# A mixture-of-experts layer whose results are weighted in the PSUM copy and scatter-added into x in memory

## The diff under test

Routing weights are computed ahead of the first block and stored to `w_rows`; a copy of x is stored to `x_rows`, with three tiles of spare rows for the rows past an expert's count, and the rows of the core's own tiles are also stored to `y_rows`. For each whole block GpSimd gathers the weights, one for each row; ScalarE scales by them as it copies out of PSUM (short blocks are scaled on GpSimd), and the scatter adds into `x_rows`. At the end the sums are loaded into `x_sb`. VectorE's two multiply-adds for each of the first layer's tiles are gone; the second layer keeps them.

```diff
-            def load_pairs(m):
+            def load_sums():
+                results_out(0)
+                tiles = x_rows[0:TOK, :].rearrange("(t p) d -> p t d", p=P)
+                for n in range(TT // PER):
+                    pair_of = slice(n * PER, (n + 1) * PER)
+                    sp.dma_start(x_sb[:, pair_of, :], tiles[:, pair_of, :]).then_inc(sum_in[n], 16)
+                load_gu(V_ITEM)
...
+            def store_x():
+                tiles = x_rows.rearrange("(t p) d -> t p d", p=P)
+                for t in range(TT + 3):
+                    sp.wait_ge(x_in[t % TT // PER], 16)
+                    sp.dma_start(tiles[t], x_sb[:, t % TT, :]).then_inc(x_out, 16)
+                own = y_rows.rearrange("(c t p) d -> c p t d", c=CHOSEN, p=P)
+                for c in range(CHOSEN):
+                    sp.dma_start(own[c, :, 0:QT, :], x_sb[:, 0:QT, :]).then_inc(x_out, 16)
+
+            def store_weights():
+                sp.wait_ge(weights_ready, 1)
+                for c in range(CHOSEN):
+                    sp.dma_start(w_rows.rearrange("(c t p) w -> c p (t w)", c=CHOSEN, p=P)[c], pair_weight[:, :, c],
+                                 allow_slow_non_contiguous=True).then_inc(w_out, 16)
...
             load_gu(1)
             load_dn(1)
+            store_x()
+            store_weights()
...
+            def add_rows(row, of, done):
+                nc.gpsimd.indirect_dma_start(
+                    out=x_rows, out_offset=bass.IndirectOffsetOnAxis(ap=row, axis=0), in_=of, in_offset=None,
+                    compute_op=ALU.add).then_inc(done, 16)
+
+            def added_of_expert(e):
+                for k in range(2):
+                    pool.wait_ge(y_out[blocks.slot[0, e, k]], 16 * blocks.uses[0, e, k])
+                pool.wait_ge(short_out, 16 * (e + 1))
+
+            def add(b):
+                _, e, k = b
+                pool.wait_ge(y_copied, blocks.n[b])
+                if k == 0:
+                    if e:
+                        added_of_expert(e - 1)
+                    else:
+                        pool.wait_ge(x_out, 16 * (TT + 3 + CHOSEN))
+                add_rows(add_row[:, e, k:k + 1], y_sb[:, blocks.slot[b], :], y_out[blocks.slot[b]])
...
+            def add_short(b):
+                _, e, k = b
                 pool.wait_ge(short_moved, 16 * SHORT_PARTS * (e + 1))
+                pool.wait_ge(short_weight_in[e % 2], 16 * (e // 2 + 1))
+                nc.gpsimd.tensor_scalar(y_short[:, e % 2, :], y_short[:, e % 2, :], short_weight[:, e % 2:e % 2 + 1], None,
+                                        ALU.mult).then_inc(short_weighted, 1)
+                pool.wait_ge(short_weighted, e + 1)
+                add_rows(add_row[0:SHORT, e, k:k + 1], y_short[:, e % 2, :], short_out)
...  in GpSimd's start(m), behind the gather of block i + 3
+                    if m == 0 and i < len(blocks.plain[0]):
+                        if i == 0:
+                            pool.wait_ge(w_out, 16 * CHOSEN)
+                        gather_weight(blocks.plain[0][i])
...  in ScalarE's back_y(b)
+                if b[0] == 0 and not blocks.short(b):
+                    act.wait_ge(weight_in[slot], 16 * blocks.uses[b])
+                    nc.scalar.activation(y_sb[:, slot, :], ps[:, Y_BANK, :], ACT.Identity,
+                                         scale=own_weight[:, slot:slot + 1]).then_inc(y_copied, 1)
+                    return
...  in VectorE's route(m)
                 list_rows(m, FIRST_LISTS[m] - 1)
                 if m == 0:
+                    weights(0)
                     split_gu(0)
...  in VectorE's part of the attention
             for n in range(TT // PER):
-                for t in range(n * PER, (n + 1) * PER):
-                    combine(0, t).then_inc(x_added, 1)
                 if n == 1:
                     for u in tiles(0, 1):
                         unit(u)
-                dve.wait_ge(x_added, (n + 1) * PER)
+                dve.wait_ge(sum_in[n], 16)
                 variance(slice(n * PER, (n + 1) * PER))
```

More of the change, by code:

```diff
@@ L44 @@
 SHORT = 32
-IDENT, IOTA, ROW, TILE_ROW, SLOT_ROW, PICK, CONSTS = 0, 128, 256, 257, 265, 273, 281
+IDENT, IOTA, ROW, TILE_ROW, SLOT_ROW, PICK, SPARE, CONSTS = 0, 128, 256, 257, 265, 273, 281, 289
 class Blocks:
@@ L108, in __init__, with macaron_block @@
         self.y_full, self.y_copied, self.y_out = sem("y_full"), sem("y_copied"), sem("y_out")
-def macaron_block(nc, x, w_gu, w_dn, w_router, w_attn, b_out, consts, key_blocks, h_rows, y_rows, out):
+        self.weight_in = sem("weight_in")
+def macaron_block(nc, x, w_gu, w_dn, w_router, w_attn, b_out, consts, key_blocks, h_rows, x_rows, w_rows, y_rows, out):
     TOK, D = x.shape
@@ L332, in macaron_block @@
             not_used = sb(moe, "not_used", [P, 1])
-            not_far = sb(moe, "not_far", [P, 1])
             first_place = sb(moe, "first_place", [P, QT, 1])
@@ L337, in macaron_block @@
             beyond_row = sb(moe, "beyond_row", [P, NE], U32)
+            add_row = sb(moe, "add_row", [P, NE, KBMAX], U32)
+            past_row = sb(moe, "past_row", [P, NE, KBMAX])
+            marked = sb(moe, "marked", [P, KBMAX])
+            is_beyond = sb(moe, "is_beyond", [P, 2])
+            own_weight = sb(moe, "own_weight", [P, 3])
+            short_weight = sb(moe, "short_weight", [SHORT, 2])
         with ExitStack() as att:
@@ L373, in macaron_block @@
         pair_in = [sem(f"pair_in{n}") for n in range(2)]
+        x_out, w_out = sem("x_out"), sem("w_out")
+        weight_in, short_weight_in = [sem(f"weight_in{n}") for n in range(2)], [sem(f"short_weight_in{n}") for n in range(2)]
+        short_weighted = sem("short_weighted")
+        sum_in = [sem(f"sum_in{n}") for n in range(TT // PER)]
         stack_in = [sem(f"stack_in{n}") for n in range(GROUPS)]
@@ L399, in macaron_block @@
         rows_lo, acts_done, acts_lo = sem("rows_lo"), sem("acts_done"), sem("acts_lo")
-        x_added = sem("x_added")
+        x_added, weights_ready = sem("x_added"), sem("weights_ready")
         below_ready, neg_max_ready, outT_ready = sem("below_ready"), sem("neg_max_ready"), sem("outT_ready")
@@ L575, in load_dn, with results_out @@
                 sp.dma_start(dn_raw[:, j % 2, :], w_dn[j % NE]).then_inc(dn_in[j % 2], 16)
-            def load_pairs(m):
+            def results_out(m):
                 for slot in range(2):
@@ L581, in load_pairs @@
                 sp.wait_ge(short_out, 16 * NE)
+            def load_sums():
[5 more added lines that the diff above has]
+                load_gu(V_ITEM)
+            def load_pairs():
+                results_out(1)
+                sp.wait_ge(x_added, QT)
                 tiles = y_rows.rearrange("(c t p) d -> t p c d", c=CHOSEN, p=P)
[L583 to L587, removed]
+                for t in range(QT):
                     sp.dma_start(pair[:, t % 2, :, :], tiles[t]).then_inc(pair_in[t % 2], 16)
-                    if m == 0 and t == 1:
-                        load_gu(V_ITEM)
+            def store_x():
[11 more added lines that the diff above has]
+                                 allow_slow_non_contiguous=True).then_inc(w_out, 16)
             def store_h(m):
@@ L652, in _ @@
             load_dn(1)
+            store_x()
+            store_weights()
             run_blocks(sp, 0, lambda plain: None, start(0), lambda i, before: None, sweep(0))
-            load_pairs(0)
+            load_sums()
             def stack_keys(g):
@@ L698, in _ @@
             run_blocks(sp, 1, lambda plain: None, start(1), lambda i, before: None, sweep(1))
-            load_pairs(1)
+            load_pairs()
             out_tiles = out.rearrange("(t p) d -> p t d", p=P)
             for t in range(QT):
-                sp.wait_ge(x_added, TT + QT + t + 1)
+                sp.wait_ge(x_added, QT + t + 1)
                 sp.dma_start(out_tiles[:, t, :], x_sb[:, t, :]).then_inc(out_done, 16)
@@ L719, in gather, with gather_weight @@
                 ).then_inc(rows_in[slot], 16)
+            def gather_weight(b):
+                m, e, k = b
+                short = blocks.short(b)
+                to = short_weight[:, e % 2:e % 2 + 1] if short else own_weight[:, blocks.slot[b]:blocks.slot[b] + 1]
+                nc.gpsimd.indirect_dma_start(
+                    out=to, out_offset=None, in_=w_rows,
+                    in_offset=bass.IndirectOffsetOnAxis(ap=result_row[0:SHORT if short else P, e, k:k + 1], axis=0)
+                ).then_inc(short_weight_in[e % 2] if short else weight_in[blocks.slot[b]], 16)
+            def add_rows(row, of, done):
+                nc.gpsimd.indirect_dma_start(
+                    out=x_rows, out_offset=bass.IndirectOffsetOnAxis(ap=row, axis=0), in_=of, in_offset=None,
[13 more added lines that the diff above has]
+                add_rows(add_row[:, e, k:k + 1], y_sb[:, blocks.slot[b], :], y_out[blocks.slot[b]])
             def scatter(b):
@@ L729, in scatter @@
                 ).then_inc(y_out[slot], 16)
```

(81 more changed lines are left out.)

## The computation

```python
x = x + 0.5 * ffn(layernorm(x))      # first layer: 8 experts, top 2, H = 352
x = x + attention(layernorm(x))      # 16 heads of 32
x = x + 0.5 * ffn(layernorm(x))      # same weights again

def ffn(h):                          # h: tokens x 512
    vals, idx = lax.top_k(softmax(h @ router_w.T), 2)
    vals = vals / vals.sum(axis=-1, keepdims=True)
    combine = zeros((T, E)).at[arange(T)[:, None], idx].add(vals)
    for e in experts:
        gate, up = split(h @ gate_up[e].T, 2)
        y = silu(gate) * up @ down[e].T
        out = out + combine[:, e][:, None] * y
    return out
```

## The kernel as it stood

| | |
|---|---|
| time, median of 3 runs | 499.7 us (497.59 to 512.43) |
| profiled execution | 497.93 us, span of its slowest core 496.1 us |
| busy share of the span | PE 81%, DVE 66%, ACT 44%, POOL 27% |
| granted TensorE clock, mean of the core | 0.931 |
| DMA | 71.69 MB, mean 145 GB/s |

### Its profile

One profiled execution on the slowest core, in us unless ns is written; L12 is line 12 of the kernel. 1 busy time (PEld: TensorE's weight loads), 2 busy tenths in 40 slices (PEclk: granted clock), 3 DMA queues, 4 the chain that ended last, 5 costly groups with the idle time before them and its releaser, 6 DMA issues.

```text
span 496.1 us, 7916 instructions; the slowest of 8 cores (491.3 to 496.1 us)
## 1 busy us (share of the span) xinstructions
PE 400.0 (81%) x2892; PEld 312.6 (63%) x2892; DVE 325.6 (66%) x711; ACT 219.1 (44%) x350; POOL 132.5 (27%) x137
## 2 busy tenths in 40 slices
PE   4717999999988985367899997998778686798984
PEld 4415787887877874356687654655444476787872
DVE  3887674654653632599455177694878754999977
ACT  1823453453443542135314434435247323776850
POOL 0014143343342312015010034142343601445320
PEclk9956999999999999569899999998899977898999
DMA  7973565565475214738346205008300510699832
GB/s 212 321 205 113 175 199 199 149 200 207 146 204 182 70 44 138 220 122 165 85 96 180 65 2 117 12 6 212 155 3 15 219 44 18 181 289 308 295 103 106
DMA packets 21762, 71.69 MB, mean 145 GB/s; under 512 B 4390, under 2 KB 7078, under 8 KB 19152
## 3 DMA queue, kind: packets, MB, share of 16 engines
q1 hardware_dynamic: 17504, 59.43, 39.7%
q0 software_dynamic: 4208, 11.63, 8.0%
HBM read 54.17 MB, written 9.44 MB: 128 GB/s over the span
## 4 chain that ended last, share of the span: by engine, by line
PE 48%; DVE 27%; DMA 9%; issue 7%; ACT 5%; POOL 3%; SPq 0%; DVEq 0%; POOLq 0%; ACTq 0%
PE ps L1577 29%; DMA pair<-y_rows 4%; DVE gu_lo L1094 4%; PE ps L1890 3%; PE ps L1862 3%; DMA rows<-h_rows,token_row 3%; DVE block_max L1451 2%; PE ps L1716 2%; PE ps L1668 2%; POOL x_sb L820 2%; DVE x_sb L1397 2%; DMA x_sb<-x 2%; DVE stats L1120 1%; PE ps L1870 1%; PE ps L1902 1%
## 5 line engine op out<-in xcount | busy, mean ns | idle before, releaser
L1094 DVE TENSOR_TENSOR gu_lo<-gu_raw,gu_hi 128x704 fp32r<-128x704 f32 (+1 forms) x69 | 66.2, 992 | 19.4 <-ACT gu_hi L838 18.8
L838 ACT ACTIVATE gu_hi<-gu_raw 128x704 fp32r<-128x704 f32 (+1 forms) x80 | 56.4, 755 | 3.2 <-issue 3.2
L716 POOL DMA_INDIRECT rows<-h_rows,token_row x31 | 35.8, 1156 | 78.4 <-DVE result_row L1231 63.4
L726 POOL DMA_INDIRECT y_rows<-y_sb,result_row x22 | 22.9, 1041 | 121.3 <-ACT y_sb L921 108.3
L921 ACT ACTIVATE y_sb<-ps 128x512 f32<-128x512 f32 (+1 forms) x32 | 16.6, 517 | 78.6 <-PE ps L1577 60.6
L820 POOL TENSOR_TENSOR x_sb<-x_sb,bias 128x256 f32<-128x256 f32 x28 | 22.5, 803 | 99.3 <-DVE bias L1494 98.4
L1058 ACT ACTIVATE pair<-ps 128x1024 f32<-128x1024 f32 x32 | 32.7, 1024 | 34.9 <-PE ps L1902 34.5
L1451 DVE TENSOR_REDUCE block_max<-ps 128x4 f32<-128x512 f32 x64 | 41.8, 686 | 7.6 <-PE ps L1862 7.2
L1577 PE MATMUL ps<-gu_hi,rowsT_hi 128*128 128x352 f32 x192 | 44.1, 352 | 0.9 <-issue 0.9
L1577 PE MATMUL ps<-gu_hi,rowsT_lo 128*128 128x352 f32 x192 | 39.1, 326 | 0.0
L1577 PE MATMUL ps<-gu_lo,rowsT_hi 128*128 128x352 f32 x192 | 39.1, 326 | 0.0
(11 more groups left out here) (177 smaller groups left out, 809.0 us busy)
## 6 DMA issues: line engine op xcount, KB each, us to landing
gu_raw<-w_gu SPq DMA_DIRECT2D x16, 1408.0 KB
dn_raw<-w_dn SPq DMA_DIRECT2D x16, 768.0 KB
pair<-y_rows SPq DMA_DIRECT2D x10, 512.0 KB, 4.3
gu_raw<-w_attn SPq DMA_DIRECT2D x4, 1024.0 KB
kst<-kT_hi SPq DMA_DIRECT2D x24, 128.0 KB, 2.4
x_sb<-x SPq DMA_DIRECT2D x4, 512.0 KB, 8.4
h_rows<-h_sb SPq DMA_DIRECT2D x6, 256.0 KB, 7.7
kst<-kT_lo SPq DMA_DIRECT2D x12, 128.0 KB, 2.4
```

The costliest lines, as they stand in the source:

```text
L716: nc.gpsimd.indirect_dma_start(out=rows[0:rows_of_block, slot, :], out_offset=None, in_=h_rows, in_offset=bass.IndirectOffsetOnAxis(ap=tok ...
L838: nc.scalar.activation(gu_hi[:, j % 2, cols], gu_raw[place][:, cols], ACT.Copy).then_inc(gu_hi_done, 1)
L1094: v.tensor_tensor(gu_lo[:, j % 2, cols], gu_raw[raw_place(j)[0]][:, cols], gu_hi[:, j % 2, cols].bitcast(F32), ALU.subtract).then_inc(gu_l ...
```

## Measured

The kernel now needs 5.2% more time.

The changed kernel took 526.62 us (median of 4 runs, 520.55 to 527.83); the kernel before took 506.06 us beside it (497.59 to 512.49). The ratio is 1.052, with a 95% interval of 1.034 to 1.070: slower. In some executions of most kernels here, the cores of a die or of both are granted a lower clock (0.78 to 0.89 instead of some 0.93) and take longer, so the ratios are those of the fast executions and not those of the medians. The forecast was 499 us, from 488 to 511, with the highest chance on no difference. In the profiled execution (520.55 us) the cores end apart, which they did not before (491.3 to 496.1 us): cores 0 to 3 after 503.9 to 512.1 us, cores 4 to 7 after 515.8 to 518.8 us.

What follows compares the result with a forecast made beforehand. TensorE was taken to bound the first layer's expert blocks, VectorE some 30 us behind them. Gain 7 to 8 us, cost 6 to 9: 499.7 less 7.5 plus 7 gives 499 us, 8 times in 10 between 488 and 511.

Steps and rivals of the forecast that it cites:

- VectorE sets the pace behind the first layer, and 7 to 8 us come back there.: Behind the first layer's expert blocks: VectorE sets the pace for about 30 us; removing sixteen multiply-adds gains 7 to 8 us.
- The adding scatter may land later, but no second wait follows.: Behind the first layer's last result: the adding scatter may land later than 4 us, but sums come without a second wait.
- The weights cost VectorE 2.5 us ahead of the first split.: Ahead of the first block: some nine small VectorE operations, estimated 2.5 us, stand before the 3.29 us first split.
- Stores of x make the first rows 3 us later.: At the start: about 3.8 MB of stores of x share the engines with the first gathers, estimated 3 us later landing.
- One to three us of waiting for the weights.: At the start: GpSimd or ScalarE waits 1 to 3 us for the 2,048 four-byte weights.
- its strongest way to fail: At the start: weight stores last 15 us longer than estimated, GpSimd holds back later rows, TensorE idles; about 512 us.
- Small gathers and slower adds are hidden behind TensorE in the later blocks, give or take 1 us.: In the later blocks: 16 small gathers and slower additions are hidden behind TensorE, give or take 1 us.

## Looking back

### Why the prediction was wrong

The forecast was 499 us, no difference. The kernel became 5.2% slower (526.62 us; ratio 1.052, 1.034 to 1.070).

**The main cause is the way of the routing weights through memory and GpSimd: one store of 2,048 four-byte pieces with a wait for it, 24 gathers, and eight multiplications.** With all of that left out and the rest of the change kept, the cores ended after 494.6 us in the mean, against 493.4 us for the kernel before and 515.7 us for the changed kernel with its two sequences swapped. All three ran on one chip, and the means are over the cores whose granted clock was above 0.9. Two parts of it were shown one at a time. With the same weights stored as 128 pieces of 64 bytes, the first whole scatter came 9 us earlier (65.8 instead of 75.0 us), and the ratio fell to 1.030. With the eight multiplications alone left out, the expert loop of cores 4 to 7 fell from 152.1 to 142.9 us. On cores 0 to 3 that changed nothing clear (139.8 and 139.2 us).

Stretches below are means over the profiled execution: up to the first scatter of a whole block, from there to the last one in the first layer (the expert loop), and from there to the end (the tail). Point by point:

- *VectorE sets the pace behind the first layer, and 7 to 8 us come back there.* Right, and a little more: from the last scatter to the end the cores took 290.3 us in the mean instead of 299.4, which is 9.0 us. TensorE went from 23.21 us busy in 33 us (core 0) to 28.41 us (core 7), and its granted clock from 0.81 to 0.94.
- *The adding scatter may land later, but no second wait follows.* Right: 4.79 us to landing at that place and 5.08 for the first sums, against 4.13 and 7.15.
- *The weights cost VectorE 2.5 us ahead of the first split.* Hidden. They took 1.7 us (35.58 to 37.27 us on core 7), and the split behind them ended at 40.61 us, before the first rows were used at 42.96 us.
- *Stores of x make the first rows 3 us later.* The right mechanism, mis-sized. They were used 7 us later in the mean (45.0 instead of 38.0 us), and the kernel with only the stores of x and the adds had its first whole scatter 5.5 us later than before. With the weights stored ahead of x, the first rows came at 37.5 us.
- *One to three us of waiting for the weights.* **This step failed first.** GpSimd waited 16.6 us on core 7, since the weights landed 19.2 to 23.9 us after issue. A gather of rows stood behind this wait in GpSimd's order, so TensorE waited too. The first whole scatter came 15.2 us late instead of some 7. The prediction had named this as its strongest way to fail, with 15 us more of waiting and an end at about 512 us. But it put only 1 to 3 us into its sum, with nothing measured behind that size. Storing the weights ahead of x did not help (ratio 1.060): the small pieces still took 16.4 to 19.7 us to land.
- *Small gathers and slower adds are hidden behind TensorE in the later blocks, give or take 1 us.* **This step failed as well**, by 11.4 us in the mean and by 16 us on cores 4 to 7, and the prediction had not named it at all as a way to fail. It counted 16 gathers of weights where the kernel has 24, left out the eight multiplications on GpSimd, and did not lay GpSimd's work of one expert out in order. Every expert now has a burst: the add of a block, the multiplication, the short add, a gather, a weight gather, the next add, and four more gathers, about 15 us in one piece on core 7 (95.41 to 110.3 us) out of 22. Before, it was two pieces of about 4 us out of 18.7. Writing instead of adding took 5 us off on cores 0 to 3 (135.7 against 141.1 us) and nothing on the others, where the loop was longer with it (160.2 against 151.6 us).

Without the weights' way, the rest of the sum held: 5.5 us for the stores of x and 2.7 us in the loop, less 7 us in the tail, leave 1.2 us.

GpSimd's work for one expert on core 7, in the kernel before:

```profile
79.01 1.00 POOL L726 DMA_INDIRECT y_rows<-y_sb,result_row  x1 [7.81 <-ACT y_sb L921]
80.36 0.96 POOL L734 DMA_INDIRECT y_rows<-pair,result_row  x1 [0.34 <-issue]
81.59 0.90 POOL L716 DMA_INDIRECT rows<-h_rows,token_row  x1 [0.27 <-issue]
85.64 1.01 POOL L726 DMA_INDIRECT y_rows<-y_sb,result_row  x1 [3.15 <-ACT y_sb L921]
86.92 1.72 POOL L716 DMA_INDIRECT rows<-h_rows,token_row  x1 [0.27 <-issue]
88.90 0.97 POOL L716 DMA_INDIRECT rows<-h_rows,token_row  x1 [0.27 <-issue]
```

And in the changed kernel. After the first add, nothing but the short add waits for data; each line waits for the one above:

```profile
95.41 1.62 POOL L770 DMA_INDIRECT x_rows<-y_sb,add_row  x1 [6.20 <-ACT y_sb L1010]
96.50 2.41 POOL L804 TENSOR_SCALAR pair<-pair,short_weight 32x512 f32<-32x512 f32 x1
99.20 1.39 POOL L770 DMA_INDIRECT x_rows<-pair,add_row  x1 [0.28 <-POOL pair L804]
100.85 0.94 POOL L753 DMA_INDIRECT rows<-h_rows,token_row  x1 [0.27 <-issue]
...
103.22 2.14 POOL L770 DMA_INDIRECT x_rows<-y_sb,add_row  x1 [0.27 <-issue]
105.63 1.01 POOL L753 DMA_INDIRECT rows<-h_rows,token_row  x1 [0.27 <-issue]
```

What stays open: why the same loop is 10 us slower on cores 4 to 7. Swapping the two sequences left it there (139.8 and 152.1 us), so it is not the data, and the kernel before shows nothing of it (135 us on all). In the changed kernel only cores 4 to 7 have waits in the loop without a visible releaser, 38.6 us of them on core 7 from 80 to 200 us. These went with the gathers and multiplications left out. With the multiplications alone left out they stayed: the longest fell from 6.4 to 3.2 us on core 7 and rose from 3.7 to 5.6 us on core 6. That GpSimd's burst itself is what delays these cores is the reading that fits, and through which part of the chip it would act was not shown.

### What to carry to other kernels

When a value of a few bytes per row is needed in another order, count the pieces and not the bytes, and ask who stands behind the wait for them in program order: here 8 KB in four-byte pieces cost 9 us, and 3.8 MB of stores beside it 5.5 us. An engine with a low busy share can still be full in each round of the loop; lay its instructions of one round out in order before adding to them. And where a tail is shortened by moving work into a loop, price the loop per round: 1.6 us in each of seven rounds, 11.4 us in all, ate the 9.0 us that the tail gave back.

### What was not expected of the hardware

- A store of 8 KB in 2,048 pieces took 16.4 to 23.9 us to land (core 7, two orders of the stores); in 128 pieces, behind the same stores of x, 12.4 us.
- An indirect scatter that adds took 1.6 us to issue and 6.3 us to land (median, core 0), one that writes 1.0 and 3.2 us.
- The two halves of the chip ran the same loop in 141.1 and 151.6 us, without a difference in granted clock (0.922 to 0.931 and 0.919 to 0.931 over the whole span, 0.97 to 0.99 and 0.96 to 1.00 from 75 to 220 us). With writing scatters the halves differed by 24.5 us: 135.7 and 160.2 us. In that kernel some of TensorE's instructions on core 5 come singly, with gaps, while GpSimd issues its burst (29 gaps of this kind, 13.0 us, from 80 to 200 us; none on core 0):

```profile
156.57 0.30 PE L1854 MATMUL ps<-dn_raw,pair 96*32 96x128 f32 x2 [0.24 <-issue]
157.31 0.29 PE L1854 MATMUL ps<-dn_raw,pair 96*32 96x128 f32 x1 [0.45 <-issue]
```
